# Graph attention layer with residual and layer norm: the low part of the transposed x on GpSimd

**Profiler page.** One profiled execution on the slowest core, in us unless ns is written; L12 is line 12 of the kernel. 1 busy time (PEld: TensorE's weight loads), 2 busy tenths in 40 slices (PEclk: granted clock), 3 DMA queues, 4 the chain that ended last, 5 costly groups with the idle time before them and its releaser, 6 DMA issues.

```text
span 1903.7 us, 28079 instructions
## 1 busy us (share of the span) xinstructions
PE 1875.3 (99%) x8256; PEld 1540.7 (81%) x8256; DVE 1396.4 (73%) x2697; ACT 1005.1 (53%) x1513; POOL 296.6 (16%) x1034
## 2 busy tenths in 40 slices
PE   7999999999999999999999999999999999999996
PEld 6888888888888888888888888888888888888885
DVE  5677767777777777777777777777777767777776
ACT  4346554455544465544555445554446554455546
POOL 0011111111111111111111111111111111111112
PEclk9999999999999999999999999999999999999998
DMA  7344443344433444334444444443344443344422
GB/s 282 94 155 146 154 143 132 132 143 159 145 134 129 155 159 152 133 130 148 143 154 143 132 132 148 164 141 132 132 159 149 154 137 132 139 143 154 143 100 100
DMA packets 93477, 273.99 MB, mean 144 GB/s; under 512 B 10384, under 2 KB 10384, under 8 KB 93328
## 3 DMA queue, kind: packets, MB, share of 16 engines
q1 hardware_dynamic: 93456, 273.72, 42.6%
HBM read 206.57 MB, written 67.11 MB: 144 GB/s over the span
## 4 chain that ended last, share of the span: by engine, by line
PE 98%; DMA 1%; DVE 0%; ACT 0%; POOL 0%; SPq 0%; issue 0%; POOLq 0%; DVEq 0%
PE Wh_ps L229 25%; PE Wh_ps L231 24%; PE Wh_ps L230 24%; PE hp_ps L249 12%; PE hp_ps L247 12%; DMA elu_neg<-in_a 0%; PE wide_ps L281 0%; DVE W_low L493 0%; DMA z<-in_W 0%; POOL rstd L596 0%; POOL var_eps L594 0%; ACT z L316 0%; DVE xT_low L400 0%; DVE a_sum L499 0%; ACT a_sum L322 0%
## 5 line engine op out<-in xcount | busy, mean ns | idle before, releaser
L229 PE MATMUL Wh_ps<-W_high,xT_high 128*128 128x512 f32 x2048 | 802.8, 392 | 11.5 <-DVE xT_low L400 11.5
L230 PE MATMUL Wh_ps<-W_low,xT_high 128*128 128x512 f32 x2048 | 798.5, 390 | 0.0
L231 PE MATMUL Wh_ps<-W_high,xT_low 128*128 128x512 f32 x2048 | 798.4, 390 | 0.0
L229 PEld LDWEIGHTS Wh_ps<-W_high,xT_high 128*128 128x128 f32 x2048 | 385.4, 188 | 92.1 <-issue 8.8
L231 PEld LDWEIGHTS Wh_ps<-W_high,xT_low 128*128 128x128 f32 x2048 | 385.4, 188 | 80.9
L230 PEld LDWEIGHTS Wh_ps<-W_low,xT_high 128*128 128x128 f32 x2048 | 385.6, 188 | 79.1
L424 DVE TENSOR_TENSOR Wh_low<-Wh_ps,Wh_high 128x512 fp32r<-128x512 f32 x256 | 176.4, 689 | 305.7 <-ACT Wh_high L357 303.7
L249 PE MATMUL hp_ps<-Wh_low,adjT 128*128 128x512 f32 x1024 | 398.5, 389 | 0.1
L247 PE MATMUL hp_ps<-Wh_high,adjT 128*128 128x512 f32 x1024 | 398.3, 389 | 0.0
L357 ACT ACTIVATE Wh_high<-Wh_ps 128x512 fp32r<-128x512 f32 x256 | 150.9, 589 | 264.2 <-PE Wh_ps L231 264.2
L485 DVE TENSOR_TENSOR z<-hp_ps,att_scale 128x512 f32<-128x512 f32 x256 | 177.1, 692 | 151.8 <-PE hp_ps L249 147.6
(11 more groups left out here) (63 smaller groups left out, 1187.4 us busy)
## 6 DMA issues: line engine op xcount, KB each, us to landing
xT_tile<-in_xT SPq DMA_DIRECT2D x128, 512.0 KB, 4.8
x_tile<-in_x SPq DMA_DIRECT2D x128, 512.0 KB, 3.3
out<-z SPq DMA_DIRECT2D x128, 512.0 KB, 3.9
adjT_tile<-in_adjT SPq DMA_DIRECT2D x128, 256.0 KB, 2.6
adj_tile<-in_adj SPq DMA_DIRECT2D x128, 256.0 KB, 2.8
z<-in_W SPq DMA_DIRECT2D x8, 512.0 KB, 4.9
elu_neg<-in_a SPq DMA_DIRECT2D x1, 1024.0 KB, 8.8
```

The source lines that it names most:

```text
L229: nc.tensor.matmul(bank[:], high, W_high[:, k, cols], start=(k == 0), stop=False)
L230: nc.tensor.matmul(bank[:], high, W_low[:, k, cols], start=False, stop=False)
L231: return nc.tensor.matmul(bank[:], low, W_high[:, k, cols], start=False, stop=(k == K - 1))
```

**Old kernel.**

| what | value |
|---|---|
| median of 3 runs | 1906.15 us |
| the profiled execution, its own time | 1905.46 us |
| its span | 1903.7 us |
| PE busy | 1875.3 us (99%) |
| DVE (VectorE) busy | 1396.4 us (73%) |
| ACT (ScalarE) busy | 1005.1 us (53%) |
| POOL (GpSimd) busy | 296.6 us (16%) |
| L400, the low part of the transposed x | 128 times, 155.9 us, 1218 ns each |

**Computes.**

```python
Wh = jnp.matmul(h, W)                                   # h is x
Wh = Wh.reshape(B, N, H, F).transpose(0, 2, 1, 3)
Wh1 = jnp.matmul(Wh, a[:, :, :F, :])
Wh2 = jnp.matmul(Wh, a[:, :, F:, :])
e = jax.nn.leaky_relu(Wh1 + Wh2, negative_slope=ALPHA)
att = jnp.where(mask, NEG_INF, e)                       # mask: adj == 0
att = jax.nn.softmax(att, axis=-1)
att = att * adj_weight[:, None, :, :]                   # adj_weight is adj
h_prime = jnp.matmul(att, Wh)
...
return jax.nn.elu(h_prime)
# and around it: x = _layernorm(x + layer(x))
```

**Modification.** The subtraction that makes `xT_low` is issued by GpSimd, and no longer by VectorE. On GpSimd it stands ahead of the same tile's `row_bounds`, the first one ahead of the loop. Operands, buffers and semaphores are the same.

```diff
         @block.vector
         def _(dve):
-            def split_x(n, t):
-                dve.wait_ge(xT_high_ready, n + 1)
-                nc.vector.tensor_tensor(xT_low[:, t % 2, :, :], xT_tile[:, t % 2, :, :],
-                                        xT_high[:, t % 2, :, :].bitcast(F32),
-                                        ALU.subtract).then_inc(xT_low_ready, 1)
...
                 nc.vector.tensor_tensor(W_low[:, k, :], z[:, k % T, :], W_high[:, k, :].bitcast(F32),
                                         ALU.subtract).then_inc(W_low_ready, 1)
-                if k == 0:
-                    split_x(0, 0)
...
                     if not first:
                         add_x(n - T, b - 1, t)
-                    if t < T - 1 or not last:
-                        split_x(n + 1, t + 1)
                     count_neighbours(b, n, t, first and t == 0)
                     split_adj(n, t)
...
+            def split_x(n, t):
+                pool.wait_ge(xT_high_ready, n + 1)
+                pool.tensor_tensor(xT_low[:, t % 2, :, :], xT_tile[:, t % 2, :, :],
+                                   xT_high[:, t % 2, :, :].bitcast(F32), ALU.subtract).then_inc(xT_low_ready, 1)
...
             def batch(b, first, last):
                 for t in range(T):
                     n = T * b + t
+                    if t < T - 1 or not last:
+                        split_x(n + 1, t + 1)
                     row_bounds(n, t, first and t == 0)
                     if not first:
                         inverse_std(n - T, t)
 
+            split_x(0, 0)
             over_batches(pool, batch)
```

**Estimate beforehand.** The prediction took TensorE, busy for 99% of the span, to bound the kernel, so only its waits counted: 1906 us + 22 for later adjacency splits - 1.5 net at the start, about 1927 us, range 1897 to 1937.

**Effect.** New time over old: 1.006, so slower.

The kernel with the change takes 1917.79 us (median of 4 runs, 1917.01 to 1917.89), the kernel before 1906.17 us beside it: ratio 1.006, 95% interval 1.0042 to 1.0077. It is 11.6 us slower. The profiled execution has a span of 1916.1 us, 12.4 us more than before.

The account below looks back on a forecast made before the run.

Parts of the forecast that it names:

- strongest way to the other side: GpSimd's reads don't hold VectorE up: some 8 of 13.2 us recovered, 2 us at the start, 1896 us; faster by over 0.2%: 0.18.
- the engines block each other: GpSimd's subtraction waits for VectorE's residual add to end at 872.1, then holds the path, delaying the adjacency split.
- GpSimd takes twice VectorE's time: Wide subtraction on GpSimd: assumed twice VectorE's 1.22 us, 2.4 us, from a possible one to three times.
- TensorE waits 0.7 us more a batch, 22 us in all: Each batch's last tile: adjacency split starts at 874.5 in place of 873.80, delaying TensorE in each of 32 batches.
- 13.2 us of waits for the reduction were there to win: Last tile of a batch: TensorE's 30 waits of 0.44 us for the small reduction would go, were the engines independent.
- the start gains 1.5 us net: Second tile's subtraction avoids the queue behind a's late load (2.70 us idle); the first comes about 1.2 us later.

**Why the prediction was right about the direction and the cause, and missed on three sizes.**

The change moved one subtraction per tile from VectorE to GpSimd; forecast were 1927 us, measured 1917.8 us, from 1906.2 us. The range, 1897 to 1937 us, was wide, and it left out the 1896 us of the prediction's own strongest way to the other side.

**The main cause.** GpSimd's wide subtraction and VectorE's operations with two SBUF inputs don't run side by side: the later one stands until the earlier is done. In each batch's last tile the block falls on VectorE's adjacency split (the subtraction that makes `adjT_low`: 0.69 us, now 2.29), behind which stands the small reduction that TensorE waits for. That reduction loses 1.60 us to the block and gains only the 1.13 us of the subtraction that has left VectorE's queue. The difference costs TensorE 0.47 us in each of 30 batches, 14.1 us; with 3.6 us gained at the start and a single stall of 1.9 us the profiled span grew by 12.4 us. Shown twice: with only the last tile's subtraction back on VectorE the kernel took 1902.6 us, though the splits of the second and third tiles stayed blocked; with the reduction put ahead of the still blocked split it took 1899.4 us.

**That the engines block each other** was read from one row: a one-column GpSimd operation of 0.57 us beside a VectorE operation with two SBUF inputs, 0.19 us elsewhere. Right. The Trainium skill, page "SBUF — State Buffer", section "Who interferes with whom", states that a VectorE instruction with two SBUF inputs contends with a GpSimd instruction that reads SBUF, that the port pair they share is an exclusive lock, and that issue order decides who blocks. The traces agree: 2.29 us for 0.69, and 0.68 us unchanged with one SBUF input.

**That GpSimd takes twice VectorE's time** was an assumption: 2.4 us. Measured unhindered: 2.40 us on average with the subtraction put behind the adjacency split, 2.36 at the least, against 1.22, a factor of 1.97. The Trainium skill, page "GPSIMD Engine Reference", section "3.1 Elementwise — side-by-side cycle accounting", gives 1.96 for an addition of two float32 inputs of 2048 elements; for the subtraction of 1024 here the trace agrees.

**That TensorE waits 0.7 us more a batch, 22 us in all**, failed in size: 0.47 us, 14.1 us. The forecast laid the two operations end to end (872.1 plus 2.4). By the traces each handover comes 0.1 to 0.2 us before the holder's row ends. GpSimd has the path by about 876.50 (2.90 less 2.40 behind 876.00), while the residual add's row ends at 876.65; VectorE has it by 878.76 (879.45 less 0.69), while GpSimd's row ends at 878.90. From the Wh eviction that opens the stretch to the reduction it is 6.41 us now (872.97 to 879.38), 0.48 more than the 5.93 us between these two rows before:

```profile
868.47 0.69 DVE L424 TENSOR_TENSOR Wh_low<-Wh_ps,Wh_high 128x512 fp32r<-128x512 f32 x1 [2.33 <-ACT Wh_high L357]
...
874.40 0.15 DVE L526 TENSOR_SCALAR_CACHE_REDUCE wide_row<-adj_sq_sum 128x4 f32<-128x4 f32 x1
```

The count was off too: 32 batches were taken, and the first and the last lose nothing (TensorE's step over the small matmul is 0.44 us there, before and after).

**That 13.2 us of waits for the reduction were there to win** (8 of them, in the way to the other side) failed too. Before the weight load of the small matmul TensorE idles 0.35 us in each batch even where VectorE is far ahead (11.3 us over the run with the reduction put ahead of the split); only 0.09 us of each 0.44, 2.6 us in all, were a wait for VectorE. In TensorE's starts, the step over the small matmul is 0.53 us before, 1.00 after and 0.44 with the reduction ahead.

**That the start gains 1.5 us net** was too little: 3.6 us. TensorE began 1.24 us later as foreseen (10.06 against 8.82), but began the first product's last matmul only 0.7 us later (23.14 against 22.46), since TensorE came from steps of 0.43 us to steps of 0.23 at nearly the same time in both traces (the record of a granted clock of 1.00, the 2.4 GHz level, begins at 14.92 before and 15.06 after): 11 of the long steps in place of 14. That part is luck: in the four other kernels with the same start this record begins anywhere from 13.1 to 15.3 us. And the pause of 2.70 us ahead of the second tile had a price of its own, as two stretches of TensorE in the trace before show (from:to, length in us, busy, granted clock, DMA share, GB/s):

```profile
22.60:25.50 2.90, 0.24 (x2) 0.94 1.06 396
25.50:28.50 3.00, 2.96 (x7) 0.50 0.99 366
```

Behind it the granted clock was 0.50, the 1.2 GHz level, and seven starts in a row were 0.37 to 0.60 us apart, 1.5 us more than at 0.227. Without the pause the same stretch was granted 1.00. So the second tile began 2.17 us earlier (23.37 against 25.54) and saved 1.5 us more. Over the five kernels with this start the first small matmul came 3.0 to 3.9 us earlier than before. With the start's two subtractions alone on GpSimd the kernel took 1902.2 us.

**What was left out:** a single stall of 1.9 us ahead of the third batch's aggregation. It shows at the same place with the last tile's subtraction back on VectorE (that interval is 60.49 us in place of 58.47). With GpSimd's subtraction behind the adjacency split, where the kernel took 1913.1 us, it is larger, and a second one stands a batch earlier (8.8 us lost in all). With the reduction put ahead it is absent (58.41 us). TensorE's rows around it in the changed kernel:

```profile
174.59 0.39 PE L231 MATMUL Wh_ps<-W_high,xT_low 128*128 128x512 f32 x1
176.57 0.49 PE L247 MATMUL hp_ps<-Wh_high,adjT 128*128 128x512 f32 x1 [1.59 <-DVE Wh_low L418]
```

The profile puts the wait down to VectorE's low part of Wh. But in the kernel this matmul needs the low part of the batch's first tile only, ready long before; and with the subtraction behind the adjacency split TensorE starts 0.95 us after the named operation ended. The traces show something else at that moment: one packet of 16 KB on the queue that the profile calls "q8 instruction". It lands at 174.96, and the matmul starts 1.61 us later. The matmul starts 1.61 us behind such a packet in the other two kernels with this stall as well (174.40 and 176.01; 178.67 and 180.28). In the three kernels without it, the kernel before among them, the packet lands 1.8 to 2.6 us ahead of the matmul. So TensorE's program arriving late is the likely cause. It isn't shown: no run changed it, and what moves the packet's time stays open.

**What to carry to other kernels.**

Work moved from VectorE to an idle GpSimd isn't free for VectorE: look for the VectorE operations with two SBUF inputs that will run beside it, take as their delay what is left of the GpSimd operation when they are issued (1.74 us by the rows here, 1.60 us measured), less the time of the work that left VectorE's queue (1.13 us), and ask whether the last engine to arrive stands behind one of them. If it does, put what it waits for ahead of the blocked operation: here the same change with that one swap took 1899.4 us in place of 1917.8. Against the 1907.0 us of the kernel before that is 7.6 us, of which the start gives 3.8; the 126 subtractions moved behind the start gave nothing that shows. About 2.6 us are the old wait for the reduction, which the swap may remove without any move; that wasn't run. An idle time before a small instruction is a wait only so far as it goes away when its releaser comes early; of 0.44 us here 0.35 stayed.

**What the runs showed of the hardware that was not expected.**

- The block shows as duration, not as idle time: VectorE's busy time rose by 6 us although 156 us of work had left it.
- It hits small operations as hard: a step over 48 columns, 0.19 us alone, took 1.07 us until just behind the end of GpSimd's operation, and a VectorE operation with one PSUM and one SBUF input ran beside the same GpSimd operation at its usual 0.68 us.
- Each handover comes 0.1 to 0.2 us before the end of the holder's row, as worked out from rows: 876.50 against 876.65 and 878.76 against 878.90.
- A pause of 2.70 us of TensorE was followed by 3 us at a granted clock of 0.50, which cost another 1.5 us: the pause cost more than half as much again. Behind the stall of 1.59 us it stayed at 1.00.
- In three kernels the aggregation's first matmul started 1.61 us behind the landing of a 16 KB instruction packet.
